# Products with the values placed behind the band and content products in every iteration, with the opening loads on two queues and changed first and last iterations

## The edit

Four things. (1) In every iteration TensorE now runs band, content, and then the products with the values; before, iterations 1 to 6 ran the values first, and only 0 and 7 had this order. (2) In the opening the pixels and token biases are loaded through the queue of ScalarE, the fine pixels go ahead of the qk weights, ScalarE rounds the qk weights after the coarse rows are written, and one idle product fewer fills the wait. (3) In iteration 0 the dense plan is moved forward by up to a slot, and SyncE issues the stores and loads of the next quad's first two bands between the moves of its values and not behind them all. (4) From the last iteration on all four banks turn for all products, and the last `down` waits for its inputs one by one. The split of the third weight group stands ahead of a norm step, and its rounding comes right after qk 7.

```diff
@@ -137,12 +137,12 @@
     (7, 2): [("down", 2)],
 }
 PLAN_FIRST = {
-    (0, 0): [("qk", 0), ("qk", 1)],
-    (1, 0): [("qk", 2), ("qk", 3)],
-    (2, 0): [("qk", 4), ("qk", 5)],
-    (3, 0): [("qk", 6), ("qk", 7)],
-    (4, 0): [("v", 0)],
-    (5, 0): [("v", 1), ("bias", 0)],
+    (0, 0): [("qk", 0), ("qk", 1), ("qk", 2)],
+    (1, 0): [("qk", 3), ("qk", 4)],
+    (2, 0): [("qk", 5), ("qk", 6), ("qk", 7)],
+    (3, 0): [("v", 0)],
+    (4, 0): [("v", 1)],
+    (5, 0): [("bias", 0)],
     (6, 0): [("v", 2)],
     (6, 1): [("norm1", 0)],
     (7, 0): [("norm1", 1)],
@@ -229,7 +229,7 @@
     for q, item in product_order():
         if q in (None, 0):
             ring = tuple(range(BANKS))
-        elif q == NQ:
+        elif q >= NQ - 1:
             ring = POST_BANKS + PRE_BANKS
         else:
             ring = PRE_BANKS if item[0] in ("xt", "qk", "v", "rel") else POST_BANKS
@@ -473,16 +473,11 @@
                 sp.dma_start(w_b_raw(c0, c1), ins["w_b"][:, c0:c1]).then_inc(ld[name], 16)
 
             sp.dma_start(w_tok0, ins["w0"]).then_inc(ld["w0"], 16)
-            sp.dma_start(pix_early[:, :, 0:G * FINE], ins["pix_fine"][:, :, 0:G * FINE]).then_inc(ld["fine0"], 16)
             sp.dma_start(w_tok1, ins["w1"]).then_inc(ld["w1"], 16)
-            sp.dma_start(pix[:, 0], ins["pix"][:, 0]).then_inc(ld["pix0"], 16)
-            sp.dma_start(b_tok[:, :, :], ins["b_tok"]).then_inc(ld["btok"], 16)
-            for sub in range(1, SUB):
-                sp.dma_start(pix[:, sub], ins["pix"][:, sub]).then_inc(ld[f"pix{sub}"], 16)
             for sub in range(SUB):
                 sp.dma_start(w_tok2[:, sub], ins["w2"][:, sub]).then_inc(ld[f"w2{sub}"], 16)
+            sp.dma_start(pix_early[:, :, G * FINE:], ins["pix_fine"][:, :, G * FINE:EARLY * FINE]).then_inc(ld["fine"], 16)
             load_weights("qk", WQ, WV)
-            sp.dma_start(pix_early[:, :, G * FINE:], ins["pix_fine"][:, :, G * FINE:EARLY * FINE]).then_inc(ld["fine"], 16)
             sp.dma_start(pix_late, ins["pix_fine"][:, :, EARLY * FINE:]).then_inc(ld["late"], 16)
             sp.dma_start(w_rk, ins["w_rk"]).then_inc(ld["rk"], 16)
             sp.dma_start(windows, ins["windows"]).then_inc(ld["rk"], 16)
@@ -581,7 +576,15 @@
                     skew(q, 3)
                 if q + 2 < NQ:
                     load_quad(q + 2, q % 2)
-                if q + 1 < NQ:
+                if q == 0:
+                    move_values(1, 1, (0,))
+                    store_band(1, 0)
+                    move_values(1, 1, (1,))
+                    load_band(1, 0)
+                    store_band(1, 1)
+                    move_values(1, 1, (2,))
+                    load_band(1, 1)
+                elif q + 1 < NQ:
                     move_values(q + 1, (q + 1) % 2, range(len(TILES)))
                     skew(q + 1, 0)
                     skew(q + 1, 1)
@@ -673,8 +676,8 @@
             split(1)
             pool.wait_ge(ld["const"], 32)
             bias(0, 0, 0)
+            split(2)
             work["norm1"](1, 1, 0)
-            split(2)
             passes(iteration, tail)
 
 
@@ -689,7 +692,7 @@
             keep_streaming(3)
             for i, (kind, t) in enumerate(TOK_TILES):
                 if i == 2:
-                    keep_streaming(2)
+                    keep_streaming(1)
                 if i == 0:
                     pe.wait_ge(ld["w0"], 16)
                     pe.wait_ge(ld["fine0"], 16)
@@ -902,10 +905,12 @@
                 bank, full = take("down", q, j)
                 if q == 0 and j == 0:
                     pe.wait_ge(ld["out"], 16)
-                if j == 0:
+                if j == 0 and q < NQ - 1:
                     for m in range(MH):
                         evacuated(pe, "up", q, m)
                 for m in range(MH):
+                    if j == 0 and q == NQ - 1:
+                        evacuated(pe, "up", q, m)
                     last = nc.tensor.matmul(bank[0:rows, 0:D], hid[:, m, t0:t0 + rows], w_out[:, m, :],
                                             start=(m == 0), stop=(m == MH - 1))
                 last.then_inc(full, 1)
@@ -914,14 +919,11 @@
 
             def iteration(q, par):
                 for slot in range(HALVES):
-                    if not edge(q):
-                        weighted_values(lagged(q, par, slot, LAG_VALUES))
                     where = rel_image(q, slot)
                     if where is not None:
                         rel(where[0], where[0] % 2, where[1])
                     content(lagged(q, par, slot, 0))
-                    if edge(q):
-                        weighted_values(lagged(q, par, slot, LAG_VALUES))
+                    weighted_values(lagged(q, par, slot, LAG_VALUES))
                     if probs_ahead(q, slot):
                         probs_transpose(lagged(q, par, slot, LAG_PROBS))
                     dense(work, q, slot, 0)
@@ -1059,11 +1061,15 @@
                 nc.scalar.copy(w_hi[:, c0:c1], w_a_raw[:, c0:c1]).then_inc(w_hi_done, 1)
                 nc.scalar.copy(w_bhi[:, c0:c1], w_b_raw(c0, c1)).then_inc(w_hi_done, 1)
 
+            act.dma_start(pix_early[:, :, 0:G * FINE], ins["pix_fine"][:, :, 0:G * FINE]).then_inc(ld["fine0"], 16)
+            act.dma_start(pix[:, 0], ins["pix"][:, 0]).then_inc(ld["pix0"], 16)
+            act.dma_start(b_tok[:, :, :], ins["b_tok"]).then_inc(ld["btok"], 16)
+            for sub in range(1, SUB):
+                act.dma_start(pix[:, sub], ins["pix"][:, sub]).then_inc(ld[f"pix{sub}"], 16)
+
             for i, (kind, t) in enumerate(TOK_TILES):
                 if i == REST:
                     break
-                if i == LARGE:
-                    round_weights(0)
                 act.wait_ge(tok_add, i + 1)
                 size = TOK_SIZE[kind]
                 rows = h_dram[:, FIRST_TOKEN[size]:FIRST_TOKEN[size] + GRIDS[size] ** 2, :]
@@ -1078,6 +1084,7 @@
                 for Y in range(2):
                     act.dma_start(rows[Y], tok_sb[64 * Y:64 * Y + 64, i, :]).then_inc(coarse_wr, 16)
 
+            round_weights(0)
             act.wait_ge(coarse_wr, COARSE_WRITES * 16)
             act.wait_ge(first_wr, FIRST_WRITES * 16)
             act.wait_ge(cls_wr, 16)
@@ -1096,7 +1103,8 @@
                     work[kind](q, q, n)
                 if (kind, n) == ("qk", 3):
                     round_weights(1)
-            round_weights(2)
+                if (kind, n) == ("qk", 7):
+                    round_weights(2)
             act.wait_ge(ld["bin"], 16)
             passes(iteration, tail)
 
```

## The computation

```python
h = concat([cls, patches8 @ W0 + b0, patches16 @ W1 + b1, patches32 @ W2 + b2], axis=1)   # 32 x 85 x 192
x = layernorm(h)
q = (x @ Wq) * 64 ** -0.5; k = x @ Wk; v = x @ Wv          # 8 heads, 64 / 64 / 96 wide
content = einsum('bhtk,bhsk->bhts', q + r_w_bias, k)
rel = einsum('bhtk,rhk->bhtr', q + r_r_bias, pos_emb @ Wrk)  # 2T-1 positions
rel = relative_shift(rel)                                  # a skew: row t is read T-1-t further on
attn = softmax(content + rel)
h = h + (einsum('bhts,bhsv->bhtv', attn, v) @ Wo + bo)
x = layernorm(h)
h = h + gelu(x @ Win + bin) @ Wout                          # 192 -> 768 -> 192
```

## Baseline

| | |
|---|---|
| time, median of 3 (lowest, highest) | 417.55 us (417.31, 419.71) |
| profiled execution: time; span of the core | 417.65 us; 415.9 us |
| granted TensorE clock, mean | 0.992 |
| PE busy, span 120 to 360 us | 238.68 of 240 us, clock 1.00 |
| PE busy, span 80 to 100 us | 15.58 of 20 us, clock 0.91 |
| PE busy, span 360 to 380 us | 16.62 of 20 us, clock 0.91 |
| PE busy, span 380 to 400, 400 to 416 us | 17.94 of 20, 12.13 of 16 us |
| DVE, ACT, POOL busy over the span | 263.0, 176.4, 91.9 us |

### Its profile

How to read it: one execution, slowest core, us unless ns; L and a number is a source line. 1 busy time by engine, 2 the same in 40 slices (tenths; PEclk the granted TensorE clock), 3 DMA queues, 4 the chain that set the end, 5 groups by cost and what they waited for, 6 DMA issues and landing times.

```text
span 415.9 us, 12394 instructions
## 1 busy us (share of the span) xinstructions
PE 396.3 (95%) x5014; PEld 362.8 (87%) x5014; DVE 263.0 (63%) x678; ACT 176.4 (42%) x356; POOL 91.9 (22%) x124
## 2 busy tenths in 40 slices
PE   7999998869999999999999999999999999969896
PEld 4998997759999999999999999999999998869786
DVE  0126578875749675786759674967497757863521
ACT  0111455523482347334653366234823474236431
POOL 3041542410223122311212031202231222221200
PEclk9999999998999999999999999999999999989999
DMA  7986765552534244422344144405342344410000
GB/s 243 410 210 190 257 145 126 139 128 52 125 94 105 57 106 100 110 67 59 99 116 105 31 122 104 103 24 132 93 100 57 82 97 103 92 33 9 10 18 25
DMA packets 43976, 44.48 MB, mean 107 GB/s; under 512 B 27040, under 2 KB 35760, under 8 KB 43920
## 3 DMA queue, kind: packets, MB, share of 16 engines
q1 hardware_dynamic: 42432, 42.72, 39.1%
q10 hardware_dynamic: 1456, 0.95, 0.8%
q0 software_dynamic: 32, 0.02, 0.1%
HBM read 20.11 MB, written 15.23 MB: 85 GB/s over the span
## 4 chain that ended last, share of the span: by engine, by line
PE 75%; DVE 8%; DMA 6%; SPq 5%; issue 3%; ACT 2%; POOLq 0%; POOL 0%; DVEq 0%; ACTq 0%
PE work_ps L758 11%; PE work_ps L909 11%; PE work_ps L896 9%; PE work_ps L870 9%; PE work_ps L772 9%; PE ot_ps L856 6%; PE s_ps L826 4%; PE pt_ps L838 4%; DMA hid<-in_pix_fine 4%; PE work_ps L784 3%; PE work_ps L782 2%; SPq L514 2%; PE work_ps L715 2%; DMA r_scratch<-arena_r 2%; DVE shifted L1186 1%
## 5 line engine op out<-in xcount | busy, mean ns | idle before, releaser
L647 POOL TENSOR_TENSOR arena_p<-arena_p,precip 85x340 f32<-85x340 f32 x64 | 48.1, 752 | 222.6 <-DVE precip L1197 222.6
L1195 DVE TENSOR_REDUCE psums<-arena_p 85x4 f32<-85x340 f32 x64 | 31.4, 491 | 43.9 <-ACT arena_p L991 43.7
L991 ACT ACTIVATE arena_p<-shifted 85x340 f32<-85x340 f32 x64 | 30.5, 486 | 66.6 <-DVE shifted L1186 66.5
L909 PE MATMUL work_ps<-w_out,hid 128*114 128x192 f32 (+1 forms) x288 | 53.0, 336 | 3.3 <-DVE x_lo L1222 2.6
L1163 DVE TENSOR_TENSOR arena_r<-work_ps,rel_bias 106x508 f32<-106x508 f32 x64 | 40.7, 678 | 19.6 <-PE work_ps L784 17.7
L870 PE MATMUL work_ps<-w_o,arena_o 128*114 128x192 f32 (+1 forms) x288 | 51.2, 327 | 1.3 <-ACT arena_o L1009 1.3
L909 PEld LDWEIGHTS work_ps<-w_out,hid 128*114 128x114 f32 (+1 forms) x288 | 47.1, 182 | 4.7 <-DVE x_lo L1222 2.9
L870 PEld LDWEIGHTS work_ps<-w_o,arena_o 128*114 128x114 f32 (+1 forms) x288 | 46.0, 178 | 1.7 <-issue 1.6
L1000 ACT COPY arena_p<-pt_ps 85x340 f32<-85x340 f32 x64 | 27.9, 437 | 44.6 <-PE pt_ps L838 44.0
L1186 DVE TENSOR_TENSOR shifted<-st_sb,smax 85x340 f32<-85x340 f32 x64 | 36.1, 564 | 2.2
L856 PE MATMUL ot_ps<-arena_p,arena_v 85*32 85x85 f32 x1536 | 35.1, 238 | 1.6 <-ACT arena_p L1000 1.6
(11 more groups left out here) (126 smaller groups left out, 808.9 us busy)
## 6 DMA issues: line engine op xcount, KB each, us to landing
r_scratch<-arena_r SPq DMA_DIRECT2D x64, 127.0 KB
arena_r<-r_scratch SPq DMA_DIRECT2D x32, 212.5 KB
arena_v<-v_tiles SPq DMA_DIRECT2D x16, 240.0 KB
arena_v<-in_w SPq DMA_DIRECT2D x4, 576.0 KB, 9.7
arena_v<-v_tiles SPq DMA_DIRECT2D x16, 144.0 KB
arena_r<-in_pix SPq DMA_DIRECT2D x4, 384.0 KB, 7.2
r_scratch<-arena_r SPq DMA_DIRECT2D x32, 43.7 KB
out_h<-y_sb SPq DMA_DIRECT2D x16, 85.5 KB
```

Of the source, the lines that this page charges most:

```text
L647: nc.gpsimd.tensor_tensor(probn[:, buf], prob[:, buf], precip[:, buf].unsqueeze(2).to_broadcast([T, HH, T]), ALU.mult).then_inc(probn_done, 1)
L909: last = nc.tensor.matmul(bank[0:rows, 0:D], hid[:, m, t0:t0 + rows], w_out[:, m, :], start=(m == 0), stop=(m == MH - 1))
```

## A guess before measuring

TensorE was taken to bound the kernel, busy 99% from 120 to 360 us. Gains of 10.7 us less 7 us for the order were netted to about 4 us, giving 413.6 us, range 408.5 to 418.0.

## On the chip

Change in run time: +1.2%.

The changed kernel takes 422.63 us, median of 4 runs (421.52 to 423.44), against 417.43 us for the kernel before: a ratio of 1.0115, 95% interval 1.0077 to 1.0153. It is slower by about 5 us. Its profiled execution took 423.26 us, with a span of 421.2 us.

What follows compares the result with a forecast made beforehand.

Steps and rivals of the forecast that it cites:

- The order: Iterations 1 to 6: with the band first, it waits some 0.6 us for a bank, twice in each; 7 us lost.
- The opening: Opening: one idle product fewer, pixels on their own queue and no short wait for fine pixels gain 1.8 us.
- Iterations 0 and 1: Start of iteration 1: quad 1's band stored about 5 us earlier removes waits of 1.72 and 1.77 us; 4.7 us gained.
- The end: Iteration 7: held products fill a 2.62 us bank wait, 3.7 us gained; last down, inputs waited for singly, 0.5 us.
- The gains of 10.7 us: Opening, start of iteration 1, iteration 7 and last down: 1.8, 4.7, 3.7 and 0.5 us gained, together 10.7 us.
- My way to the other side: Order costs over 1 us at each of twelve places, bands' earlier stores don't free iteration 1: about 419.5 us; no chance given.

## Looking back

### Why the prediction was wrong

I had forecast 413.6 us, faster by 4 us; it is 422.63 us, slower by 5.2 us. Main cause of the slowdown: the new order of band (query times windowed keys), content products and products with the values makes TensorE wait for a PSUM bank ahead of the band, twice in each of iterations 1 to 6. Put into the kernel before with nothing else, it cost 8.85 us (426.68 beside 417.83 us); taken out of the changed kernel, it gave back 9.5 us (413.14 us). Second cause: the opening loads on two queues, 3.8 us (418.84 us with the loads back on one queue). The other parts are a gain of 6.0 us (411.48 beside 417.48 us), which the two costs outweigh. The order I had priced at 7 us. What I had wrong was above all the opening, a gain in my sum and a loss on the chip: in the two profiles it is 5.0 us of loss up to the first content product where I had 1.8 us of gain, 6.8 of the 9 us by which I missed.

**The order: mechanism right, size a little too small.** I had said that the products with the values had covered the emptying of the bank of qk 5 or v 1, and that without them the band waits 0.6 us at twelve places, 7 us. The band waits 0.65 us at the place that I had looked at, and a kernel with the new order alone shows twelve such waits with 7.6 us in all. An iteration grew from 44.21 to 45.67 us, by 1.46 us; six of them make 8.8 us. (The 8.85 us above hold something else too: in that kernel the wait behind the band of quad 1 grew from 1.7 to 3.8 us.) With the old order only in the two slots where a product into the same banks stands right ahead, all of it came back (413.27 us), and at both such places looked at, the band starts 0.10 us after the copy out of the bank ends. So the bank is the cause and not the order as such.

**The opening: the step that failed, and it failed in its sign.** I had counted 1.8 us of gain, from one idle product fewer and from pixels that come on a queue of their own. I read the wait for pixels at 9.80 us and the unbroken work behind it, and took the second queue for added speed. But the transfer engines were already full (a busy share of 1.03 between 10 and 20 us, before and after), the second queue moved no more (365 to 383 GB/s there, and 379 to 392 GB/s with the same loads on one queue), and one queue had been doing something that two don't: it kept the weights for the large patches, 2.36 MB that are needed last, behind the pixels. Issued at 1.65 us and not at 5.93 us, they ran beside the pixels, which took 13.2 us from issue to landing and not 7.2. TensorE began the middle patches 2.2 us later and waited again before each tile, at a granted clock of 0.92 and 0.91, and the first qk product came 3.9 us later. With the loads back on one queue it came 3.0 us earlier than that. Part of the 3.9 us is this one execution: in two more profiles with the two queues, where the clock stayed at 1.00, it came at 41.9 and 41.8 us, and in two with one queue and that clock at 38.9 and 39.1 us. The difference is 3 us at either clock. That the queue is the cause is shown by putting it back; that it acts through the early weights is read from the transfers and not tested by itself.

Even on one queue the 1.8 us weren't safe. The idle product less and the fine pixels ahead of the qk weights start the fine patches at 23.8 us and not at 26.2. In one profile TensorE then waited 1.58 us for the late pixels and the first qk product came 1.0 us later than before the change; in another the pixels were there, and it came 1.5 us earlier. A further 1.1 us goes between the first qk product and the first content product (16.6 us, 15.5 before), and this I had put at nothing. There TensorE waits for the normalized rows of quad 1. ScalarE rounds the third weight group earlier than before, so GpSimd splits it ahead of the norm step; with the norm step first the two collided, and that stretch took 18.8 us.

**Iterations 0 and 1: near in size, the parts not separated.** I had counted 4.7 us for the bands stored between the moves of the values. The wait of 1.72 us behind the band is 0.4 us now and that of 1.77 us for the normalized input is 0.7 us. The first store of quad 1's bands was issued 27.0 us after the first content product, and now 19.5 us after it. From the first content product to that of iteration 2 the kernels with the old order take 72.7 and 73.3 us, and the kernel before 77.1 us: 3.8 to 4.4 us. The clock that I counted on came back in the changed kernel (from 0.91 to 1.00 between 80 and 100 us) but not in the profile with both costs undone (0.91). The dense plan of iteration 0 changed along with the stores, and no run has one without the other.

**The end: right, less a new wait.** I had counted 4.2 us from iteration 7 on, 3.7 of them because the held products no longer wait for a bank. They follow the transposes at once and run in 2.11 us, not 3.64 us. The wait of 0.73 us ahead of the last `down` is gone as well, and the end from the first content product of iteration 7 takes 61.2 us, not 66.0 (62.9 us with both costs undone, at a clock of 0.83 between 380 and 390 us). What I missed: the ring of four banks begins with the two that the last `down` products of iteration 6 used, and so the first band of iteration 7 waits 0.73 us, also with the old order.

The sum itself was rounded in my favour: 10.7 us less 7 is 3.7 us and not 4. The gains of 10.7 us came to 6.0 us with both costs undone. The profile of that kernel says where the rest went (its span is 6.6 us shorter than before): 0.4 us gained up to the first content product where I had 1.8, 3.8 us from there to iteration 2 where I had 4.7, 0.7 us lost ahead of iteration 7, and 3.1 us gained at the end where I had 4.2. Against the gains stood not 7 us but the order's 9 and the queues' 4.

My way to the other side had the twelve waits at over 1 us each and no gain at iteration 1, and I put it at 419.5 us. Its own terms give more: 6.0 us of gains left and at least 12 us of waits make 423.5 us or more. That this lies near the 422.63 us is chance, as neither happened: the waits are 0.65 us, and the gain at iteration 1 came. I had taken the opening for sure in both.

### What to carry to other kernels

Where an engine takes its work in order, something that needs neither bank must stand between the last product into a bank and the next one into the same bank, and here 1.1 us of products were enough to hide a copy of 0.5 us. Before moving such a filler, look up for each of its places what stands ahead. A second queue added no speed where the transfer engines were full (379 to 392 GB/s on one, 365 to 383 GB/s on two): it took away the order in which the first data come. So loads that are needed late should be issued behind those that are needed first and not beside them.

Price the opening from more than one execution: the same code reached its first qk product at 41.8, 41.9 and 44.3 us.

### What the runs showed of the hardware

The fp32 normalizing operation of VectorE (tensor scalar, from SBUF to SBUF) didn't run beside a GpSimd tensor operation. Three of them took 0.96 us alone, 0.37 to 0.38 us each. While GpSimd split weights in two operations of 1.82 and 1.81 us, they took 3.94 us:

```profile
L1140 DVE TENSOR_SCALAR xn<-h_in,ln_mv,ln_rstd x3: 368/1854/1880, 51.8 to 55.3; 114x192 f32<-114x192 f32 x2, 112x192 f32<-112x192 f32 x1
```

The numbers behind the colon are the shortest, median and longest in ns: two took as long as one GpSimd operation each, and the third, begun when the split had ended, took its 0.37 us. Not every operation of VectorE is held: the three statistics operations (114x192, fp32) took 0.87 us beside the split and 0.87 us without it. The Trainium skill says in SBUF — State Buffer, section SBUF: two separate sides, that the two engines share a pair of ports that is held for a whole instruction, against VectorE where it runs in a mode that uses both of its ports. The trace agrees with a full block for whole instructions rather than a slower rate; in which mode the operation ran, no run here shows.

The idle time before a product can be named "issue" although it is a wait for a bank: all thirteen waits ahead of the band in the changed kernel are so named, 8.3 us. At the two of them looked at, and at the one that is left with the old order, the band starts 0.10 us after another engine's last reading of the bank ends (146.73 and 146.83 us, 158.07 and 158.17 us, 347.75 and 347.85 us).
